# Attention output layer norms applied behind the out-projection, gate logits as extra columns

**Profile.** One profiled execution on the slowest core, in us unless ns is written; L12 is line 12 of the kernel. 1 busy time (PEld: TensorE's weight loads), 2 busy tenths in 40 slices (PEclk: granted clock), 3 DMA queues, 4 the chain that ended last, 5 costly groups with the idle time before them and its releaser, 6 DMA issues.

```text
span 1674.5 us, 30475 instructions
## 1 busy us (share of the span) xinstructions
PE 1477.5 (88%) x8840; PEld 1254.7 (75%) x8841; DVE 862.7 (52%) x2333; ACT 487.1 (29%) x838; POOL 582.5 (35%) x397
## 2 busy tenths in 40 slices
PE   6979898788998889888885479999998999999997
PEld 5857787657887467875674368888877888888886
DVE  4544677755678556785478523333332333333333
ACT  1323344232434213442242122222222222222221
POOL 1010230131210512203245365225777775552211
PEclk9989799798999789997897689999999999999999
DMA  6010000200000200001200514111333314111111
GB/s 177 1 51 1 1 1 1 77 26 1 1 1 29 75 1 1 2 1 51 76 1 0 127 33 111 26 28 26 101 94 101 101 32 110 23 32 29 29 17 17
DMA packets 62769, 67.49 MB, mean 40 GB/s; under 512 B 20672, under 2 KB 55232, under 8 KB 62624
## 3 DMA queue, kind: packets, MB, share of 16 engines
q1 hardware_dynamic: 36736, 47.24, 8.9%
q0 software_dynamic: 15680, 18.69, 6.7%
q10 hardware_dynamic: 10224, 0.08, 0.3%
HBM read 47.96 MB, written 18.30 MB: 40 GB/s over the span
## 4 chain that ended last, share of the span: by engine, by line
PE 71%; DVE 10%; issue 6%; POOL 4%; ACT 2%; DMA 2%; POOLq 1%; DVEq 0%; ACTq 0%; SPq 0%
PE ps L658 39%; PE ps L766 5%; PE ps L935 4%; PE ps L1068 3%; PE ps L900 3%; PE ps L775 2%; PE ps L730 2%; PE ps L734 2%; PE ps L731 2%; POOL WS L586 2%; PE ps L816 2%; PE ps L719 1%; PE ps L927 1%; PE ps L804 1%; ACT PTh L1161 1%
## 5 line engine op out<-in xcount | busy, mean ns | idle before, releaser
L658 PE MATMUL ps<-WS,XTh 128*128 x1136 | 389.9, 404 | 9.8 <-POOL WS L590 8.6
L1864 DVE TENSOR_TENSOR HB<-SA,ps 128x512 f32<-128x512 f32 x142 | 97.7, 688 | 398.1 <-ACT SA L1305 398.1
L658 PEld LDWEIGHTS ps<-WS,XTh 128*128 128x128 f32 x1136 | 215.6, 190 | 56.9 <-issue 11.3
L658 PE MATMUL ps<-WS,HTh 128*128 x1136 | 237.8, 293 | 0.3 <-issue 0.3
L658 PE MATMUL ps<-WS,XTl 128*128 x568 | 225.9, 398 | 0.0
L1305 ACT ACTIVATE SA<-ps 128x512 f32<-128x512 f32 x142 | 84.9, 598 | 433.2 <-PE ps L658 433.2
L622 POOL DMA_INDIRECT out_tokens<-YB,YI x71 | 113.3, 1595 | 207.1 <-DVE YB L1874 150.0
L658 PEld LDWEIGHTS ps<-WS,HTh 128*128 128x128 f32 x1136 | 184.8, 189 | 0.5 <-issue 0.5
L658 PE MATMUL ps<-WS,HTl 128*128 x568 | 159.8, 281 | 0.0
L538 POOL TENSOR_TENSOR shared<-shared,lmx 128x384 f32<-128x384 f32 x64 | 52.9, 826 | 304.4 <-DVE lmx L1529 303.2
L568 POOL DMA_INDIRECT expert_lists<-ent,posi x64 | 61.6, 963 | 258.6 <-DVEq L1713 240.9
(11 more groups left out here) (287 smaller groups left out, 2816.0 us busy)
## 6 DMA issues: line engine op xcount, KB each, us to landing
raw<-in_W SPq DMA_DIRECT2D x16, 1024.0 KB, 8.2
raw<-in_V SPq DMA_DIRECT2D x8, 1024.0 KB, 8.1
xin<-in_x SPq DMA_DIRECT2D x4, 1024.0 KB, 4.9
xb<-in_xtok SPq DMA_DIRECT2D x4, 1024.0 KB, 5.3
out_tokens<-tb SPq DMA_DIRECT2D x4, 1024.0 KB, 4.6
normed_rows<-shared SPq DMA_DIRECT2D x4, 1024.0 KB, 7.1
EN<-expert_lists ACTq DMA_DIRECT2D x71, 1.0 KB, 1.7
XB<-normed_rows,EN POOLq DMA_INDIRECT x71, 2.8
```

What stands on the lines that cost most here:

```text
L658: mm = pe.matmul(to, left[l], right[r], start=(k == 0 and n == 0), stop=(k == last and n == 2))
L1864: dve.tensor_tensor(HB[:, h, :], SA[:, h, :], psums[h][:, 512:1024], ALU.mult).then_inc(hb_done, 1)
```

**Old kernel.**

| what | us |
|---|---|
| median of 3 runs | 1670.01 (1669.98 to 1670.44) |
| span of the profiled execution | 1674.5 |
| PE busy (share of the span) | 1477.5 (88%) |
| DVE busy | 862.7 (52%) |
| ACT busy | 487.1 (29%) |
| 114.5 to 335, 335 to 560, 560 to 781: three interleaved rounds, PE busy in each | 193.6, 192.7, 193.2 |
| the same rounds, DVE busy | 142.9, 150.4, 148.0 |
| 781 to 960: `mix(3)` alone and its scatters, PE busy | 129.1 |
| 960 to 1674: expert tiles, PE busy | 685.2 |
| 499 to 561, tail of the second round's `mix`: PE busy, DVE busy | 45.3, 46.0 |

**Task.**

```python
# t: tokens after the first stage, x = layer norm of t
local = merge(softmax(windowed q k^T) @ v)                 # 8 heads of 32, window 32
local = _ln(local, ln_l_w, ln_l_b)
qg, kx, vx = heads of gtok, x, x                           # 16 summary tokens
summ = merge(softmax(qg kx^T) @ vx)
kg, vg = heads(summ @ gk_w.T + gk_b), heads(summ @ gv_w.T + gv_b)
a2   = softmax(qs kg^T)                                    # each token over 16 summaries, per head
glob = _ln(merge(a2 @ vg), ln_g_w, ln_g_b)
t = t + concat([local, glob]) @ out_w.T + out_b
n = _ln_t(t)                                               # (t - mean) / sqrt(var + 1e-5)
topv, topi = top_k(n @ Wg, 2); w = softmax(topv)
t = t + sum over the two experts e of w_e * ((silu(n @ W[e]) * (n @ V[e])) @ W2[e])
```

**Patch.** The layer norm of the local and of the global output is no longer applied to the rows ahead of the out-projection. The norm's weight and the removal of the mean are folded into the out-projection's weights once, ahead of the rounds; what is left of each norm is a scale of one number for each row, 1/sqrt(var + eps), which DVE applies to the product as it adds it to the residual (`combine`). The global half is not formed at all: the centred values `VC` (8 heads x 16 summaries) are multiplied once a batch with the out-projection (`OG`) and with themselves (`GR`, a Gram matrix), and the variance of a row is a2 · GR · a2. The gate's 8 columns are appended to the projected ones (264 instead of 256), and likewise to the global scores' product (136 instead of 128), so that the transposes `y` and the products `lg` fall away; the top 2 are taken ahead of the last norm, and the difference of the two logits is scaled behind it. The transposes `f` fall away because the local output is already channel-major in `loT`. The counts of steps and `WEAVE` are unchanged. One more weight matrix is loaded (`outn`), and the preparation has one more product-and-drain round.

```diff
-    extra = {0: [("kg", "D")], 1: [("vg", "D")], 2: [("qk", "D"), ("qb", "D")], 11: [("a2_0", "D")], 12: [("a2_1", "D")],
-             13: [("lt0", "A")]}
+    extra = {0: [("kv", "D")], 1: [("qk", "D")], 2: [("vm", "D")], 3: [("gg", "D")], 11: [("a2_0", "D")], 12: [("a2_1", "D")],
+             13: [("lt0", "D")]}
...
-    jobs += [("a2t0", "A"), ("gl0", "D"), ("lt1", "A"), ("a2t1", "A"), ("gl1", "D")]
-    jobs += [("f0", "A"), ("f1", "A"), ("o0", "D"), ("o1", "D"), ("f2", "A"), ("f3", "A"), ("o2", "D"), ("o3", "D")]
-    return jobs + [("y0", "A"), ("lg0", "D"), ("rk0", "D"), ("y1", "A"), ("lg1", "D"), ("rk1", "D")]
+    jobs += [("a2t0", "A"), ("gl0", "D"), ("lt1", "D"), ("a2t1", "A"), ("gl1", "D")]
+    return jobs + [(f"U{t}", "D") for t in range(NT)] + [("rk0", "D"), ("rk1", "D")]
...
+    def value_means():
+        ps = job("vm")
         for k in range(CC):
-            mm = pe.matmul(ps[:, 0:HG], gqbR[:, k, :], km[k], start=(k == 0), stop=(k == CC - 1))
+            mm = pe.matmul(ps[:, 0:HG], cavg[:, :], VM[:, k].rearrange("p h g -> p (h g)"), start=(k == 0), stop=(k == CC - 1))
...
+    def value_maps():
+        ps = job("gg")
+        pe.wait_ge(vc_ready, b + 1)
+        for k in range(CC):
+            pe.matmul(ps[:, 0:C + E], VC[:, k, :], outT[:, CC + k, :], start=(k == 0), stop=(k == CC - 1))
+        for k in range(CC):
+            mm = pe.matmul(ps[:, 512:512 + HG], VC[:, k, :], VC[:, k, :], start=(k == 0), stop=(k == CC - 1))
...
-                mm = pe.matmul(ps[:, HG * t:HG * (t + 1)], xnT[:, k, at:at + P], qkb[:, k, :], start=(k == 0), stop=(k == CC - 1))
+                mm = pe.matmul(ps[:, to:to + HG + E], xnT[:, k, at:at + P], qkx[:, k, :], start=(k == 0), stop=(k == CC - 1))
...
-            mm = pe.matmul(ps[:, C * t:C * (t + 1)], a2T[:, j, t, :], VM[:, :], start=True, stop=True)
+            mm = pe.matmul(ps[:, HG * t:HG * (t + 1)], a2T[:, j, t, :], GR[:, :], start=True, stop=True)
...
-    def turn_features(j):
-        ps = job(f"f{j}")
...
-        mm.then_inc(mix_done, 1)
+    def out_project(t):
+        ps = job(f"U{t}")
+        at = slice(t * P, (t + 1) * P)
+        for c in range(CC):
+            pe.matmul(ps[:, 0:C + E], loT[:, c, at], outT[:, c, :], start=(c == 0), stop=(c == CC - 1))
+        pe.matmul(ps[:, 512:512 + C + E], a2T[:, t // 4, t % 4, :], OG[:, :], start=True, stop=True).then_inc(mix_done, 1)
...
-    gate_logits(0)
-    yield
-    ranks(0)
-    gate_logits(1)
-    yield
+    for t in range(0, NT, 2):
+        out_project(t)
+        out_project(t + 1)
+        if t == NT - 2:
+            ranks(0)
+        yield
...
-    _, _, _, _, rs, nm = norms["mix"]
-    def norm_global(j):
...
-    logits_rows(0)
+    yield
+    gate_exp(0)
+    yield
+    gate_exp(1)
...
+    def local_stats(j):
+        ps = take(f"lt{j}")
+        for t in range(4):
+            ins = dve.bn_stats(st[:, 4 * j + t, :], ps[:, C * t:C * (t + 1)])
+        ins.then_inc(drained, 1)
...
-    def norm_local(j):
-        tiles = range(4 * j, 4 * j + 4)
+    def global_stats(j):
         ps = take(f"gl{j}")
-        dve.tensor_copy(lgt[:, 4 * j:4 * j + 4, C:2 * C], ps[:, :].rearrange("p (t c) -> p t c", t=4)).then_inc(drained, 1)
-        if j == 1:
...
-            ins = dve.bn_stats(st[:, 2 * t + 1, :], lgt[:, t, C:2 * C])
+        for t in range(4):
+            n = 4 * j + t
+            ins = dve.tensor_tensor_reduce(out=a2[:, j, t, :], in0=ps[:, HG * t:HG * (t + 1)], in1=a2[:, j, t, :], scale=1.0 / C,
+                                           scalar=0.0, op0=ALU.mult, op1=ALU.add, accum_out=gvar[:, n:n + 1])
+        ins.then_inc(drained, 1)
+    def norm_both():
+        now("D", "lt1")
+        dve.sem_inc(held, 1)
+        for t in range(NT):
+            ins = dve.bn_aggr(mv[:, t, :], st[:, t, :])
         link(ins, hold=True)
-        for m in range(8 * j, 8 * j + 8):
-            ins = dve.bn_aggr(mv[:, m, :], st[:, m, :])
...
-            dve.tensor_scalar(lgt[:, t, 0:C], lgt[:, t, 0:C], rs[:, m:m + 1], nm[:, m:m + 1], ALU.mult, ALU.add).then_inc(local_normed, 1)
+        dve.tensor_scalar(vr[:, 0:NT], mv[:, 0:NT, 1], LN_EPS, None, ALU.add)
+        now("D", "gl1")
+        link(dve.tensor_scalar(vr[:, NT:2 * NT], gvar[:, :], 0.0, LN_EPS, ALU.max, ALU.add))
+        rsqrt(link, [x[:, :] for x in small])
     last = norms["last"]
+    def combine(t):
+        if t == 0:
+            dve.wait_ge(tb_biased, b + 1)
+        ps = take(f"U{t}")
+        link(dve.scalar_tensor_tensor(out=tb[:, t, :], in0=ps[:, 0:C + E], scalar=rs[:, t:t + 1], in1=tb[:, t, :],
+                                      op0=ALU.mult, op1=ALU.add))
+        dve.scalar_tensor_tensor(out=tb[:, t, :], in0=ps[:, 512:512 + C + E], scalar=rs[:, NT + t:NT + t + 1], in1=tb[:, t, :],
+                                 op0=ALU.mult, op1=ALU.add).then_inc(drained, 1)
+        now("D", f"U{t}")
+        dve.sem_inc(held, 1)
+        dve.bn_stats(last[0][:, t, :], tb[:, t, 0:C])
     def norm_last(j):
-        if j == 0:
-            dve.wait_ge(tb_biased, b + 1)
...
-                ins = dve.bn_aggr(last[1][:, t, :], last[0][:, t, :])
+        dve.sem_inc(held, 1)
+        for t in range(4 * j, 4 * j + 4):
+            ins = dve.bn_aggr(last[1][:, t, :], last[0][:, t, :])
         link(ins)
         layer_norm(link, last, 4 * j, 4 * j + 4)
+        half = slice(4 * j, 4 * j + 4)
+        dve.tensor_tensor(gd[:, half], gd[:, half], last[4][:, half], ALU.mult).then_inc(gdiff_ready, 1)
         if j == 0:
             for t in range(4):
-                dve.tensor_scalar(xr[:, t, :], tb[:, t, :], last[4][:, t:t + 1], last[5][:, t:t + 1], ALU.mult, ALU.add).then_inc(xr_dve, 1)
+                dve.tensor_scalar(xr[:, t, :], tb[:, t, 0:C], last[4][:, t:t + 1], last[5][:, t:t + 1], ALU.mult, ALU.add).then_inc(xr_dve, 1)
...
-        ps = take(f"lg{j}")
-        dve.tensor_copy(lg8[:, half, :], ps[:, 0:4 * E].rearrange("p (t e) -> p t e", t=4)).then_inc(drained, 1)
-        now("D", f"lg{j}")
-        dve.sem_inc(held, 1)
         for t in range(4 * j, 4 * j + 4):
-            ins = dve.max(m8[:, t, :], lg8[:, t, :])
+            ins = dve.max(m8[:, t, :], tb[:, t, C:C + E])
         link(ins, hold=True)
         for t in range(4 * j, 4 * j + 4):
...
-    norm_local(0)
-    yield
-    norm_local(1)
-    yield
+    global_stats(0)
+    yield
+    local_stats(1)
+    global_stats(1)
+    norm_both()
+    yield
+    combine(0)
+    combine(1)
+    yield
+    combine(2)
+    combine(3)
+    choose(0)
+    yield
+    combine(4)
+    combine(5)
+    yield
+    combine(6)
+    combine(7)
     norm_last(0)
-    yield
-    norm_last(1)
-    yield
-    choose(0)
-    yield
     enter(0)
     choose(1)
     yield
+    norm_last(1)
     enter(1)
     link(dve.tensor_copy(taken[:, :], base[:, NT, :]))
...
+for k in range(CC):
+    dve.tensor_tensor(outT[:, k, :], outT[:, k, :], psums[2][:, 0:C + E], ALU.subtract)
+dve.tensor_copy(obw[:, :], psums[3][:, 512:512 + E]).then_inc(pre_dve, 1)
```

More of the change, by code:

```diff
@@ L230, in build @@
         suT = sb("suT", [P, CC, G], stack=s1)
-        suR = sb("suR", [P, CC, H, G], stack=s1)
         kgt = sb("kgt", [P, CC, G], stack=s1)
         KM = sb("KM", [P, CC, H, G], stack=s1)
[L234 to L239, removed]
+        vgt = sb("vgt", [P, CC, G], stack=s1)
+        VM = sb("VM", [P, CC, H, G], stack=s1)
+        VC = AXT
+        OG = sb("OG", [P, C + E], stack=s1)
+        GR = sb("GR", [P, HG], stack=s1)
+        qkx = sb("qkx", [P, CC, HG + E], stack=s1)
+        qbb = sb("qbb", [P, HG], stack=s1)
+        gvar = sb("gvar", [P, NT], stack=s1)
+        xsd = sb("xsd", [P, NT], stack=s1)
+        norms = {s: tuple(sb(f"{n}_{s}", [P, tiles] + more, stack=s1) for n, tiles, more in
+                          (("st", NT, [6]), ("mv", NT, [2]), ("vr", 2 * NT, []), ("nt", 2 * NT, []), ("rs", 2 * NT, []), ("nm", NT, [])))
+                 for s in ("full", "mix", "last")}
         gme = sb("gme", [P, 2, CC], stack=s1)
@@ L280, in build @@
         ob = sb("ob", [P, C], stack=s1)
-        cols = sb("cols", [P, 10, CC], stack=s1)
-        GSC, GBI, UG, LQB, LKB, GQB, GKB, GVB, LQM0, LQM1 = range(10)
-        gvbr = sb("gvbr", [P, C], stack=s1)
+        cols = sb("cols", [P, 11, CC], stack=s1)
+        GSC, GBI, UG, LQB, LKB, GQB, GKB, GVB, LQM0, LQM1, OB = range(11)
+        obw = sb("obw", [P, E], stack=s1)
         outb = sb("outb", [P, C], stack=s1)
@@ L826, in token_values, with token_projections @@
                     mm.then_inc(mix_done, 1)
-                def token_keys():
-                    ps = job("kg")
-                    pe.wait_ge(sur_ready, b + 1)
+                def token_projections():
+                    ps = job("kv")
+                    now("D", "sm")
                     for m in range(CC):
-                        for k in range(CC):
-                            mm = pe.matmul(ps[:, 512 * m:512 * m + G], gkT[:, k, m * P:(m + 1) * P], suT[:, k, :], start=(k == 0), stop=(k == CC - 1))
```

(133 more changed lines are left out.)

109 lines of the change are left out of this document (44 added, 65 removed).

**After the run.** The edit hardly moved the run time (+0.43%).

| | us |
|---|---|
| changed kernel, median of 17 runs | 1677.91 (1672.44 to 1682.13) |
| kernel before, median of 17 runs beside it | 1670.03 (1666.96 to 1676.73) |
| ratio | 1.0043, 95% interval 1.0032 to 1.0054 |
| span of the profiled execution, after (before) | 1676.4 (1674.5) |

The change made the kernel 0.43% slower. A run's time is about 1.8 us more than its span (1678.18 and 1676.4 us for the profiled execution of the changed kernel). So this execution lay 0.3 us above its median and that of before some 6 us above its own, and the two traces differ by only 1.9 us where the medians differ by 7.9.

What follows compares the result with a forecast made beforehand. DVE's ordered chain was to bound the interleaved tail, at about 51 us instead of 62. Sum: 1670 - 27 (rounds) - 14 (last `mix`) + 4 (preparation) = 1633; predicted 1634 us, range 1612 to 1654.

Steps and rivals of the forecast that it cites:

- The tail becomes 11 us shorter in each interleaved round: Tail of `mix` interleaved with the next batch's `full`: bounded by DVE's ordered chain, about 51 us instead of 62.
- combines (7.7 forecast): DVE in the interleaved tail: 16 `combine` operations take 7.7 us in place of 2.7 us of additions.
- 48 matmul records (11 forecast): PE in the interleaved tail: the out-projection's 64 matmul records (14.3 us) become 48, about 11 us.
- each round becomes 11 less 2 us shorter, and three rounds 27: Interleaved rounds: the tail's 11 us less 2 us for new per-batch maps, 27 us saved over three rounds.
- The maps computed once a batch cost 2 us: Earlier in each round than the tail: the new per-batch maps give back about 2 us.
- The last stage, where `mix` runs alone, gives 14 us: Last `mix`, first global product to first entries ready for the scatter: about 36 us instead of 50, 14 us saved.
- The preparation ahead of the rounds costs 4 us: Preparation before the rounds: the extra work adds about 4 us.
- The expert phase stays: Expert phase after the last `mix`: its length does not change.
- The named way to end slower: Low granted clock (0.63 late in tail) spreads over out-projection and next projections, DVE chain grows: about 1680 us; slower 0.04.

**Why the prediction was wrong.**

1634 us (1612 to 1654), clearly faster, was forecast; 1677.9 was measured, slower than the kernel before.

The main cause: the next batch's image arrived late. The SyncE queue loads it behind the storing of the current batch's rows, and the change made this store late: the last norm of the second half, on which it hangs, now stands behind the expert-list entries and the second top-2 choice, and the tail around it is shorter. In the second round the second of the two transfers that make up the store started 39.9 us after the tail began, and 20.4 us ahead of the next round, in the kernel before; in the changed kernel it started 49.5 us after the tail began, and 0.9 us behind the start of the next round. The load followed 14.6 us later instead of 7.6. So the image landed 21.9 us behind the next round's start, where it had landed 5.3 us ahead of it, 14 us ahead of its use. The tensor engine, whose order is static, stood 10.5 and 9.7 us before the first small product of the next batch. With nothing changed but the load's place, ahead of the store, the changed kernel took 1651.9 us, where the kernel before took 1667.4 on the same chip; the same move in the kernel before brought nothing (ratio 1.0005, 0.9986 to 1.0024), and holding back the store in the kernel before made it 15 us slower (1682.5 us).

Point by point:

- The tail becomes 11 us shorter in each interleaved round: right for the tail itself, as traced in the second round: 60.2 to 48.6 us, 11.6 less, with 7.8 us of combines (7.7 forecast) and 11.0 us of the tensor engine's time for the out-projection's 48 matmul records (11 forecast).
- So each round becomes 11 less 2 us shorter, and three rounds 27: this step failed. It took a shorter tail for a shorter round, asked only what the tensor and the vector engine do, and put at nothing what the tail releases and when. The three rounds together took 648.2 us against 666.7, 18.5 less, nearly all of it in the first, which no store precedes (221.1 to 205.9); the second grew by 0.7 and the third fell by 4.0. With the load moved they took 633.7 us, 33 less.
- The maps computed once a batch cost 2 us: of the right order. In the last stage, where nothing else fills in, the stretch from the first projection to the first global product grew from 106.9 to 115.2 us. Of these 8.3 us, 4.4 are again the late store: the score operands share their buffer with the stored rows, and the tensor engine stood that long for the scalar engine behind it. About 4 us remain for the added jobs and their drains; with the second half's last norm moved ahead, where this wait did not occur, the stretch took 108.6 us, and 111.1 with both moves.
- The last stage, where `mix` runs alone, gives 14 us: the second term that failed. From its first global product to the first entries it took 39.7 us instead of 50.0, 10.3 less. But the stage as a whole grew from 191.0 to 195.6: 8.3 us went in the stretch above and 6.6 behind the entries. Most of these 6.6 are the late store too: in the kernel before with nothing but the store held back, the same stretch grew by 4.6 us. In the changed kernel the load of the first tile's entries took 9.1 us to land instead of 1.7. The queue loads the next expert's weights behind the store, so a late store puts them near the entries' load. Over the eight kernels traced this load took 1.7 to 2.7 us where the weights' loads had been started about 20 us or more ahead of it, 3.8 to 4.7 where 10 to 12 us ahead, and 9.1 us in the changed kernel, where 4.9 us ahead. That the one slows the other is likely from this order; no run tested it alone.
- The preparation ahead of the rounds costs 4 us: mis-sized. The stretch grew from 10.3 to 22.4 us, 12.1 more, and from 10.3 to 20.7 in the trace with the load moved. It was counted as one product-and-drain step of the kind seen before. There is one such step more, but there are 36 matmul records more in all and more to drain in each step, on a chain on which the tensor engine ran at a granted clock of 0.50, the lower of its two levels, 1.2 GHz. With 32 of the added records and their drains left out, the first round started 8.9 us earlier. In the trace of the changed kernel another 3.7 us came from the stage ahead of the preparation, where the granted clock was 0.94 from 46 to 75 us and not 1.00; that dip came and went in runs of both kernels and is not the change's.
- The expert phase stays: right, 702.2 us in both.
- The named way to end slower was a low granted clock spread over the next projections. The clock did fall at the border (0.77 over the first 25 us of the third round, 0.93 before), but behind the wait and not as its cause: with the load moved it was 0.89, while the tail ahead of it was unchanged.

The sum by stretches, from the two traces: +15.8 at the start, -15.2, +0.7 and -4.0 in the rounds, +4.6 in the last stage, 0 in the experts: +1.9 us between the profiled executions, where the medians differ by 7.9.

The late image is not the whole of the miss. With the load moved, the changed kernel still stood 18 us above the forecast. In that trace the rounds gave more than was forecast (33 us, not 27), but the last stage gave 1.2 us and not 14, and the first round began 10.3 us later than before, not 4.

**What to carry to other kernels.**

When a reordering makes a chain shorter, list what else the old order released on its way (stores, buffer frees, loads behind them in the same queue) and compare each with its next use: here the store lost 21 us against the next round, the load behind it another 7, and 14 us of slack were there. A load that does not need the current batch's store is better issued ahead of the wait for that store: that order was worth about 23 us here once the slack was gone, and nothing while it was there. One-time preparation made of short steps that wait for each other is to be priced from rows of such a stretch: here the tensor engine ran it at a granted clock of 0.50, with one more drain to wait for.

**What the runs showed of the hardware.**

The store of the normed rows (1 MB, beside another of 1 MB) took a median of 7.1 us to land in the kernel before, where in the second round it was over before POOL's indirect scatters of entries began. It took 13.5 us in the changed kernel, where it ran beside them, and 11.5 us in the kernel before with the store held, where only its time was changed. So meeting the scatters costs such a store about 4 us. This is what the Trainium skill leads one to expect, DMA: Bandwidth & Descriptors, section Queues, rings and completion order: each DMA engine takes turns between the queues that have work for it, a packet at a time. The added 4 us agree with it in direction; no run here shows the turns themselves. The wider row pitch of `tb` in the changed kernel is not a likely reason for the rest, as the kernel with the load moved has the same pitch and its store took 11.3 us; what made the rest stays open.

Some DVE operations on a few elements were stretched while POOL worked on whole tiles: in the last stage of the changed kernel, with POOL splitting weights, the first shift of the inverse root (16 numbers a partition) stood in the chain with 4.48 us, where the same operation took 0.18 us in the second round. It began at 904.61 us and ended at 909.1, as did POOL's tensor operation of 128x2048 beside it (904.55, 4.49 us). Not every operation is held so: the eight BATCH_NORM_AGGREGATE at 901.18 took 0.64 us together beside POOL's operation of 900.88 (3.60 us), as long as in the second round. The kernel before had the like in that stage, 4.36 us on the step after the shift.
